# The order of one engine's code: products behind the lookups, and a branch hint moved

**Trace summary.** One profiled execution on the slowest core, in us unless ns is written; L12 is line 12 of the kernel. 1 busy time (PEld: TensorE's weight loads), 2 busy tenths in 40 slices (PEclk: granted clock), 3 DMA queues, 4 the chain that ended last, 5 costly groups with the idle time before them and its releaser, 6 DMA issues.

```text
span 103.5 us, 3431 instructions
## 1 busy us (share of the span) xinstructions
PE 96.3 (93%) x1510; PEld 81.4 (79%) x1510; DVE 65.1 (63%) x111; ACT 54.0 (52%) x82; POOL 64.9 (63%) x66
## 2 busy tenths in 40 slices
PE   5999975999999999999999799989999899999992
PEld 5678845878888888888887689977898688997990
DVE  3299997799899899997843283505743074616121
ACT  4379499995973994940500048402881028713220
POOL 2777778777877788877777777777777770000000
PEclk9999999999999999999999999999999999999999
DMA  1899999999994210202111122121111110000000
GB/s 31 211 298 300 409 394 386 422 403 393 409 381 150 56 52 27 57 25 57 51 51 51 51 60 57 54 57 51 51 51 51 51 51 25 0 0 0 0 0 1
DMA packets 4093, 13.51 MB, mean 131 GB/s; under 512 B 1331, under 2 KB 1333, under 8 KB 3574
## 3 DMA queue, kind: packets, MB, share of 16 engines
q1 hardware_dynamic: 2162, 9.48, 25.1%
q0 software_dynamic: 1920, 3.94, 12.5%
q10 hardware_dynamic: 4, 0.00, 0.0%
HBM read 13.42 MB, written 0.00 MB: 130 GB/s over the span
## 4 chain that ended last, share of the span: by engine, by line
PE 92%; issue 4%; ACT 1%; DVE 1%
PE bank L376 20%; PE bank L413 16%; PE prod L376 14%; PE prod L407 12%; PE bank L523 7%; PE bank L385 7%; PE bank L326 5%; PE prod L432 4%; PE bank L330 4%; PE bank L446 2%; PE bank L439 1%; PE prod L420 1%; ACT table L736 1%; PE bank L420 0%; DVE table L637 0%
## 5 line engine op out<-in xcount | busy, mean ns | idle before, releaser
L318 POOL DMA_INDIRECT emb<-in_tbl,ids_sb x60 | 64.2, 1070 | 19.4 <-issue 18.0
L543 DVE TENSOR_SCALAR mask<-ids_h,ids_sb 128x1024 fp32r<-128x1024 int16 (+1 forms) x46 | 30.6, 703 | 3.4 <-PE bank L376 1.8
L376 PE MATMUL bank<-mask,high 128*128 128x512 f32 x46 | 15.2, 393 | 0.0
L376 PE MATMUL bank<-mask,low 128*128 128x512 f32 x46 | 15.0, 390 | 0.0
L407 PE MATMUL prod<-xT 128*27 128x27 f32 x1024 | 12.8, 194 | 1.2
L407 PEld LDWEIGHTS prod<-xT 128*27 128x27 f32 x1024 | 10.7, 104 | 3.4 <-issue 2.4
L615 DVE STREAM_TRANSPOSE table<-prod 128x288 f32<-128x288 f32 (+1 forms) x8 | 4.6, 612 | 13.2 <-PE prod L407 13.2
L413 PE MATMUL bank<-table,w_sb 117*128 117x128 f32 x96 | 11.8, 279 | 0.3
L552 DVE TENSOR_TENSOR low<-table,high 128x1024 fp32r<-128x1024 f32 (+1 forms) x9 | 11.7, 1305 | 0.5 <-DMA ids_h<-in_other_ids 0.5
L413 PEld LDWEIGHTS bank<-table,w_sb 117*128 117x128 f32 x96 | 11.0, 191 | 1.0 <-ACT table L736 0.9
L666 ACT CAST high<-table 128x1024 fp32r<-128x1024 f32 (+1 forms) x9 | 9.8, 1133 | 1.3 <-DMA table<-in_resident 1.3
(11 more groups left out here) (55 smaller groups left out, 117.8 us busy)
## 6 DMA issues: line engine op xcount, KB each, us to landing
table<-in_resident SPq DMA_DIRECT2D x2, 1024.0 KB, 13.1
w_sb<-in_weights SPq DMA_DIRECT2D x1, 1792.0 KB, 17.8
table<-in_resident SPq DMA_DIRECT2D x1, 1280.0 KB, 16.8
table<-in_resident SPq DMA_DIRECT2D x4, 256.0 KB, 4.6
table<-in_resident SPq DMA_DIRECT2D x2, 512.0 KB, 8.0
emb<-in_tbl,ids_sb POOLq DMA_INDIRECT x60, 3.3
ids_h<-in_other_ids SPq DMA_DIRECT2D x1, 896.0 KB, 14.7
table<-in_resident SPq DMA_DIRECT2D x1, 640.0 KB, 11.4
```

The source lines that it names most:

```text
L318: nc.gpsimd.indirect_dma_start(out=rows(t, c), out_offset=None, in_=gathered[c], in_offset=bass.IndirectOffsetOnAxis(ap=ids_sb[:, i:i + 1] ...
L376: mm = nc.tensor.matmul(looked(r), split(part, r)[:, k * D:(k + 1) * D], made(step)[:, r % 2, :], start=(k == 0 and part is high), stop=(k ...
L543: nc.vector.tensor_scalar(made(step)[:, 0:n, :], ids_h[:, 2 * b:2 * b + n, :], col_sb[:, row:row + 1], None, ALU.is_equal).then_inc(s_mask, 1)
```

**Timings so far.**

- time, median of 3: 105.17 us
- profiled execution: its own time, its span: 105.28 us, 103.5 us
- TensorE products busy (PE), weight loads (PEld): 96.3 us (93%), 81.4 us
- VectorE, ScalarE, GpSimd busy: 65.1 us, 54.0 us, 64.9 us
- granted TensorE clock: 1.00 of 2.4 GHz in every slice
- instruction queues: q8: 4 packets, 0.07 MB; q14: 3 packets, 0.02 MB
- gathers: 60, median 3.3 us from issue to landing
- DMA: 211 to 422 GB/s from 2.6 to 31 us, about 50 later

**Task.**

```python
e = jnp.stack([tbl_0[ids[:, 0]], ..., tbl_25[ids[:, 25]]], axis=1)      # 512 x 26 x 128
combined = jnp.concatenate((dense[:, None, :], e), axis=1)               # 27 slots
inter = jnp.einsum('bfd,bgd->bfg', combined, combined)[:, iu, ju]        # pairs f < g
h = jnp.concatenate([dense, inter, dense], axis=1)
h = jnp.maximum(h @ W_top1 + b_top1, 0.0)                                # 512 wide
h = jnp.maximum(h @ W_top2 + b_top2, 0.0)                                # 256 wide
y = h @ W_top3
```

**Patch.** Three things change, all in TensorE's program. The code of the loop's body now stands in the order layers (with the dense part at their head), lookups, slot products, result. The branch from the loop's head to the lookups has no hint any more; instead the branch behind the products, to the result, has one, which is marked in the lookups ahead of the fifth pair (`HINT_AT = 4`). A turn with products now branches from the head to the products, then to the result (turns 2 to 4) or to a wait (turn 1), and then back to the layers. Of the eight warming products four stood before the spreading of the ids and four behind it; now it is two and six.

```diff
@@ -46,9 +46,11 @@
 MASKS = 6
 
 
+HINT_AT = 4
+
+
 PIECE = 4
 AHEAD = 3
-HINT_AT = 1
 
 ON_ACT = [(5,), (2, 4), (0,), (0,), (0,), ()]
 
@@ -70,7 +72,7 @@
 
 SPREAD = 2
 
-WARM_UP, WARM_KEEP = 4, 4
+WARM_UP, WARM_KEEP = 2, 6
 WARM_COLUMNS = 128
 
 
@@ -339,8 +341,6 @@
             def look_up_first():
                 for i in range(pieces):
                     first = i * PIECE
-                    if i == HINT_AT:
-                        behind = nc.tensor.mark_branch_hint_location()
                     ahead = range(first, first + (AHEAD if i == 0 else 1))
                     for r in PAIRS[0]:
                         pe.wait_ge(s_high_piece, 2 * i + r + 1)
@@ -361,7 +361,6 @@
                         for r in PAIRS[0]:
                             mm = lower(r, k)
                         mm.then_inc(s_used, 1)
-                return behind
 
             def look_up(b):
 
@@ -453,40 +452,15 @@
             pe.wait_ge(s_id_exact, 2)
             spread()
             keep_busy(WARM_KEEP).then_inc(s_warmed, 1)
-            to_lookups = look_up_first()
+            look_up_first()
             with nc.tensor.Fori(0, TILES + 1) as p:
                 here = nc.cur_bb
-                nc.tensor.br_cmp(p, 0, "pe_lookups", "pe_products", "IS_EQ").branch_hint(to_lookups)
-                with nc.body("pe_products", parent=here, valid_engines=[PE]):
-
-                    pe.wait_ge(s_ready, 2 * p)
-                    products()
+                nc.tensor.br_cmp(p, 0, "pe_lookups", "pe_tile", "IS_EQ")
+                with nc.body("pe_tile", parent=here, valid_engines=[PE]):
+                    nc.tensor.br("pe_products")
+                with nc.body("pe_layers", parent=here, valid_engines=[PE]):
                     done = (p + TILES - 1) % TILES
-                    samples = bass.ds(done * P, P)
-                    with nc.tensor.If(p == 1):
-
-                        pe.wait_ge(s_kept_last, 1)
-                    with nc.tensor.Else():
-                        result(done)
-                    dense_part(samples)
-                    nc.tensor.br("pe_layers")
-                with nc.body("pe_lookups", parent=here, valid_engines=[PE]):
-                    pe.wait_ge(s_ident, 1)
-                    for b in range(1, len(PAIRS)):
-                        if b <= NG:
-                            turn_first(b - 1)
-                        if b >= 2:
-
-                            pe.wait_ge(s_known, 2 * b - 2)
-                        look_up(b)
-
-                    pe.wait_ge(s_dense, 16)
-                    pe.wait_ge(s_known, RESIDENT - 1)
-                    pe.wait_ge(s_w1_sum, 1)
-                    pe.wait_ge(s_pack[3], 1)
-                    turn_later(1, (0,))
-                    nc.tensor.br("pe_done")
-                with nc.body("pe_layers", parent=here, valid_engines=[PE]):
+                    dense_part(bass.ds(done * P, P))
                     with nc.tensor.If(p == 1):
                         turn_later(1, (1, 2))
                     with nc.tensor.Else():
@@ -525,6 +499,35 @@
                             if half:
                                 mm.then_inc(s_l2, 1)
                     nc.tensor.br("pe_done")
+                with nc.body("pe_lookups", parent=here, valid_engines=[PE]):
+                    pe.wait_ge(s_ident, 1)
+                    for b in range(1, len(PAIRS)):
+                        if b == HINT_AT:
+                            to_result = nc.tensor.mark_branch_hint_location()
+                        if b <= NG:
+                            turn_first(b - 1)
+                        if b >= 2:
+
+                            pe.wait_ge(s_known, 2 * b - 2)
+                        look_up(b)
+
+                    pe.wait_ge(s_dense, 16)
+                    pe.wait_ge(s_known, RESIDENT - 1)
+                    pe.wait_ge(s_w1_sum, 1)
+                    pe.wait_ge(s_pack[3], 1)
+                    turn_later(1, (0,))
+                    nc.tensor.br("pe_done")
+                with nc.body("pe_products", parent=here, valid_engines=[PE]):
+
+                    pe.wait_ge(s_ready, 2 * p)
+                    products()
+                    nc.tensor.br_cmp(p, 1, "pe_result", "pe_first", "IS_NE").branch_hint(to_result)
+                with nc.body("pe_first", parent=here, valid_engines=[PE]):
+                    pe.wait_ge(s_kept_last, 1)
+                    nc.tensor.br("pe_layers")
+                with nc.body("pe_result", parent=here, valid_engines=[PE]):
+                    result((p + TILES - 1) % TILES)
+                    nc.tensor.br("pe_layers")
                 nc.switch_bb("pe_done", parent=here)
             result(TILES)
 
```

**Predicted.** The prediction took TensorE, busy for 93% of the span, to bound the kernel. Its sum was 105.17 - 1.3 (gain left) + 0.2 (new branches), about 104.1 us, range 103.4 to 104.8.

**Effect.** New time over old: 1.015, so slower.

The changed kernel takes 106.62 us (median of four runs, 106.34 to 107.11) against 105.07 us before (median of four): 1.015 times as long (95% interval 1.0101 to 1.0198). That is 1.55 us slower than before, and 2.5 us above the 104.1 us that were forecast. The profiled execution took 107.11 us, its span is 105.3 us, 1.8 us more than the 103.5 us of before.

The account below looks back on a forecast made before the run.

Parts of the forecast that it names:

- The 1.75 us at the first branch are a wait for code, and the new order ends it: Branch from first lookups to the others: TensorE's 1.75 us gap before the transposes at 16.58 us falls to about 0.1.
- Two warming products behind the spreading give 0.3 us: At the start: spreading of the ids begins about 0.6 us earlier, masks too; about 0.3 us of this reaches TensorE.
- Some 1.3 us are left, because ScalarE's mask for the third pair ends at 23.73 us: Third pair's first step, begun at 25.04 us, cannot begin before ScalarE's mask at 23.73; about 1.3 of 2 us left.
- The gathers allow no more than that: Last gather, issued at 84.11 us, lands near 87.4; its transposes ran at 88.69, so that too allows 1.3 us.
- The new branches cost 0.2 us in four turns: Branches now standing before the dense part give back some 0.2 us in four turns.
- the strongest way to slower: Loop's first jump to products not loaded: wait of 1.75 us or a little more, ending at 105.9 us; slower 0.10.

**Why the prediction was wrong.**

The main cause of the 1.55 us lost: the new order makes the lookups jump over the products to the loop's end, whose code had not been loaded. This jump took 3.77 us, where it took 0.20 before, and TensorE's products stood still for 3.12 us ahead of the first tile (53.80 to 56.92 us, 0.03 us before). With the hint put on that jump instead of the branch behind the products, and nothing else altered, the jump takes 0.32 us, the wait is gone and the kernel takes 104.14 us, where the change takes 106.62. Without any hint it takes 106.46 us, so it is the hint on the jump that gains, and not the loss of the other one.

- **"The 1.75 us at the first branch are a wait for code, and the new order ends it."** Right. The second pair's transposes follow the first lookups without a gap in the change. That it was code is shown by the kernel before without its hint: wait 4.17 us, instruction packet 2.7 us later, 108.56 us.
- **"Two warming products behind the spreading give 0.3 us."** The size was hit by luck: alone they took the time from 105.26 to 104.97 us, but not by earlier masks that let the lookups end earlier, as was said. The first lookups of that kernel ended at 14.85 us, 14.84 before; its branch hint ran 0.41 us earlier, and the code waited for at the first branch came 0.42 us earlier. In the new order there is no such wait, and the first lookups end at 14.69 us there and at 15.11 us with the hint on the jump, so the 0.3 us do not show. The sum did not rest on them.
- **"Some 1.3 us are left, because ScalarE's mask for the third pair ends at 23.73 us."** Right in mechanism, and nearly in size: the third pair did start on that mask. In the profiled execution of the change it ended at 24.03 us, behind a wait of ScalarE for a table's landing (0.81 us, 0.57 before), and 0.92 us were left at the end of the lookups. With the hint on the jump it ended at 23.77 us, and 1.20 us were left there.
- **"The gathers allow no more than that."** They did not bind. The prediction left the last gather's issue at 84.11 us; in the kernel of 104.14 us it is issued at 82.94 us, 1.17 us earlier, and its transposes run at 87.55, without a wait.
- **"The new branches cost 0.2 us in four turns."** About 0.1 us is seen: the gaps ahead of the result are 0.23, 0.15 and 0.15 us, against 0.15, 0.14 and 0.14 before.
- **The step that failed** is that the sum took one far jump away and added none. It counted the branch into the lookups, which became short (3.74 us before, 0.35 in the change), and put the jump out of them at nothing, which became long (0.20 us before, 3.77 in the change). In the old order the loop's end came behind the layers, near the lookups, and the last packet came while the lookups ran (47.99 us). In the new one 512 loads and products lie between. The prediction named this place as the strongest way to slower, with one chance in ten and 1.75 us or a little more; it blamed the products' code, and the missing code was that behind them: with the hint marked one to four pairs earlier, the jump did not wait, and the first 17 or 18 product records ran before TensorE stood. The size was also too small: 3.12 us with the change's hint, 2.87 without any. Without that wait the forecast of 104.1 us held: the kernel with the hint on the jump took 104.14.
- **The hint behind the products was not priced at all**, and did nothing for the time: 106.46 us without any hint, 106.62 with it. TensorE ran it at 35.17 us, and no packet of its code came before 53.07 us, though its target lies beside the loop's end in the code that was missing. The same mark with the jump as its branch brought the packet at 38.56 us.

The Trainium skill's "Runtime: NRT & Kernel Launch", section on instruction fetch mechanics, says that code is loaded in blocks of 16 KiB one ahead, and that a taken branch to a block outside of what is loaded waits for a DMA. The trace agrees: four packets of 0.07 MB in all, and a packet at 53.07 us in a jump that took 3.77 us. The same section of the Trainium skill holds that crossing a block in order is mostly hidden; here that is true of the lookups and not of the products, which waited 2.25 us at one when all lookups stood ahead of the loop and the code was run in its order in memory (108.09 us).

**What to carry to other kernels.**

When code blocks are moved, list every jump that is taken for the first time and ask whether its target has been loaded by then: the far jump that a new order takes away is often put in at another place. TensorE's records of the jumps show at once which one waited. A branch hint is to be judged by the instruction queue: look for its packet behind the hint instruction (3.7 to 4.8 us behind it in the kernels whose hint served). Here a hint that asked for nothing cost nothing (106.62 us with, 106.46 without), and one marked too early cost 5 us (104.14 against 109.12 us for the same hint marked one pair of tables earlier). Stretches of short instructions are the ones to watch, as the products here, whose code was needed faster than it came.

**What was not expected of the hardware.**

- A first run through products outruns the loading of code even in plain order (the wait of 2.25 us). With the hint marked two pairs earlier, 125 product records took 2.03 us from one wait for code to the next, at a granted clock of 0.50, and from the start of a packet to the end of the jump that waited for it there were 2.5 to 2.8 us (13.94 to 16.41 us before, 16.61 to 19.09 without its hint, 53.07 to 55.86 in the change). The transfer itself is 1.1 to 1.4 us of that; what fills the rest is not shown.
- Code once run stayed: the later three turns of the loop show no such wait, and in the kernel before no packet begins behind 47.99 us. The four kernels whose hint was marked one to four pairs earlier loaded six packets in place of four; whether a block was loaded twice there is not shown.
- A wait of 3.12 us was followed by a mean granted clock of 0.73 over the first tile's products (part of them at 1.2 GHz), and the two waits of the kernels at 109 us by one of 0.50 to 0.59 from 58 to 66 us. In the change this cost little: the first tile's products took 4.46 us instead of 4.07, but from the first products to the second it was 11.73 us, against 11.92 before.
